# A graph-attention layer and a graph-convolution layer in one kernel: x transposed by DMA in the opening, and G as the stationary operand in layer 2

## The edit

In the opening x is loaded once, straight into its resident tile. ScalarE and VectorE split it there into 16-bit halves, and the DMA engines transpose the halves into M. The fp32 transposes on TensorE go, also those of W. The second load of x goes. TensorE projects groups 0 to 3 to h and support, then groups 4 to 7 to h alone; their support is projected between the scores of blocks 0 and 1, and its evictions are interleaved with the first exponentials and low parts. The biases are loaded broadcast.

In layer 2, G's 128 by 128 parts are stationary and AT moves, 512 rows of the output at a time, so that the aggregate comes out transposed already. It is split to 16 bits, and the linear product takes six f16 matmuls for 128 rows. The self term is put into the packed adjacency by VectorE in layer 1 (`add_diagonal`), and the row scale is applied after the linear product. The last group of 512 rows is done in two pairs of blocks, and the last two blocks share one layer-norm chain.

```diff
@@ SyncE
+            def transpose_group(g):
+                sp.wait_ge(x_high, g + 1)
+                sp.dma_start_transpose(xT[g][:, 0, :, :, :].rearrange("p r k n -> p (r k) n"), xs[g % 2][:, 0, :]
+                                       ).then_inc(xt_loaded[g], 16)
+                sp.wait_ge(x_split, g + 1)
+                sp.dma_start_transpose(xT[g][:, 1, :, :, :].rearrange("p r k n -> p (r k) n"), xs[g % 2][:, 1, :]
+                                       ).then_inc(xt_loaded[g], 16)
...
+            transpose_group(0)
+            load_group(3)
+            transpose_group(1)
...
-            sp.dma_start(x1[:, :, :], x_rows).then_inc(x1_loaded, 16)
@@ TensorE
-            transpose_group(0, 0)
...
+            def project_support(g):
+                for half in range(2):
+                    m = 2 * g + half
+                    if 2 <= m <= NG:
+                        pe.wait_ge(sup_split, m - 1)
+                    elif m == NG + 1:
+                        pe.wait_ge(e_masked, 3)
+                    elif m == NG + 2:
+                        pe.wait_ge(e_masked, W)
+                    elif m > NG + 3:
+                        pe.wait_ge(sup_split, m - 3)
+                    for r in range(2):
+                        for n, (k, s, t) in enumerate(terms):
+                            last = nc.tensor.matmul(pair_of(m)[:, r, 0:D + 1], xT[g][:, s, 2 * half + r, k, :],
+                                                    w0n16[:, t, k, :], start=(n == 0), stop=(n == len(terms) - 1))
+                    last.then_inc(sup_ready, 1)
...
+            for g in range(NG // 2):
+                project_h(g)
+                project_support(g)
+            for g in range(NG // 2, NG):
+                project_h(g)
...
             scores(0, 0, first=True)
+            for g in range(NG // 2, NG):
+                project_support(g)
             for i in range(2):
-                scores(i + 1, 1 - i)
+                scores(i + 1, 1 - i, second=(i == 0))   # waits for sup_split 2*NG-1, then 2*NG
                 product(i, i, first=(i == 0))
...
-                return nc.tensor.matmul(O[c % 2][:, :], AT8[:, c // 2, jj * P:(jj + 1) * P, c % 2], G[:, jj, :],
-                                        start=(jj == 0), stop=(jj == NB - 1))
+                for k in range(KD):
+                    for s in range(2):
+                        last = nc.tensor.matmul(
+                            HB[b][k], G[:, jj, s * D + k * P:s * D + (k + 1) * P],
+                            AT8[:, 2 * b:2 * b + 2, jj * 2 * P:(jj + 1) * 2 * P],
+                            start=(jj == 0 and s == 0), stop=(jj == NB - 1 and s == 1))
...
+            def linear(j, c):
+                if not (isinstance(j, int) and j < 2):
+                    pe.wait_ge(lin_biased, j - 1)
+                for n, (k, s, m) in enumerate((k, s, m) for k in range(KD) for s, m in ((0, 0), (0, 1), (1, 2))):
+                    last = nc.tensor.matmul(LIN[c % 2], hm16_rows[:, c // 4, s, k, c % 4 // 2, c % 2, :],
+                                            w16[:, m, :, k, :], start=(n == 0), stop=(n == 3 * KD - 1))
+                last.then_inc(lin_ready, 1)
@@ ScalarE
+            act.wait_ge(negmax_ready, 1)
+            exps(0, 0, 0)
+            high_support(4)
+            exps(0, 0, 1)
+            act.wait_ge(wt_loaded, 32)
+            high_part(0, 0, 0, first=True)
+            high_support(5)
...
@@ VectorE
+            for w in range(W):
+                low_support(NG // 2 + w)
+                if w < HW:
+                    check(1, w)
+                low_part(0, 0, w)
...
+            def add_diagonal(n):
+                dve.wait_ge(u_ready, 2 * (n + 1))
+                pair = U[:, bass.ds((n - 1) * P, 2 * P)]
+                nc.vector.tensor_tensor(pair, pair, diagonal.rearrange("p l n -> p (l n)"), ALU.add
+                                        ).then_inc(diag_added, 2)
```

More of the change, by code:

```diff
@@ L324, in store_row, with reload @@
                 sp.dma_start(dest, obuf[:, b, :]).then_inc(stored[b], 16)
[L326 to L334, removed]
+            def reload(g, c, source):
+                sp.wait_ge(ag_done, g + 1)
+                sp.sem_inc(sp_passed, 1)
+                load_transposed(c, source)
+            with sp.Fori(0, NQ - 3, 2) as g0:
+                for q in range(2):
+                    for c in range(2):
+                        reload(g0 + q, 2 * q + c, adj8[bass.ds((g0 + q) * 2 * P + (AB + c) * P, P), :])
+                    for j in range(4):
+                        store_row(4 * (g0 + q) + j, j % 2,
+                                  out_rows[bass.ds(4 * (g0 + q) + j, 1)].rearrange("a p d -> (a p) d"))
+            for j in range(NB - 4 * 2, NB):
                 store_row(j, j % 2, out_rows[j])
@@ L341, in _ @@
         def _(pe):
[L342 to L357, removed]
+            terms = [(k, s, m) for k in range(KD) for s, m in ((0, 0), (0, 1), (1, 0))]
@@ L358, in project_group, with project_h @@
+            def project_h(g):
+                pe.wait_ge(xt_loaded[g], 32)
+                if g >= 2:
+                    pe.wait_ge(h_split, g - 1)
                 for m in range(KD):
                     for n, (k, s, t) in enumerate(terms):
-                        last = nc.tensor.matmul(EB[:, m * CH:(m + 1) * CH], edge16[:, s, k, m * P:(m + 1) * P],
-                                                xT[b][:, t, k, :], start=(n == 0), stop=(n == len(terms) - 1))
+                        last = nc.tensor.matmul(E[g % 2][:, m * CH:(m + 1) * CH], edge16[:, s, k, m * P:(m + 1) * P],
+                                                xT[g][:, t, :, k, :], start=(n == 0), stop=(n == len(terms) - 1))
@@ L362, in project_group @@
                 last.then_inc(h_ready, 1)
[L364 to L374, removed]
@@ L376, in _ @@
-            transpose_group(0, 0)
[L378 to L389, removed]
-            pe.wait_ge(w_split, 2)
[L391 to L398, removed]
@@ L404, in scores @@
+            pe.wait_ge(w_split, 2)
+            for g in range(NG // 2):
[3 more added lines that the diff above has]
+                project_h(g)
+            def scores(i, b, first=False, second=False):
                 pe.wait_ge(hi_staged, i + 1)
@@ L407, in scores @@
                 for w in range(W):
-                    if first and w == 1:
-                        pe.wait_ge(h_split, NG)
-                    if first and w == 2:
+                    if first:
+                        pe.wait_ge(h_split, (NG - 1, NG, NG, NG)[w])
                         pe.wait_ge(sup_split, NG)
+                    if second:
+                        pe.wait_ge(sup_split, 2 * NG - (1, 0, 0, 0)[w])
                     if w >= NE:
@@ L443, in degrees @@
                 for t in range(NB):
-                    last = nc.tensor.matmul(HT_BANK[:, t:t + 1], colsum16[:, t * P:(t + 1) * P], ones16[:, 0:1],
+                    last = nc.tensor.matmul(DEG_BANK[:, t:t + 1], colsum16[:, t * P:(t + 1) * P], ones16[:, 0:1],
                                             start=True, stop=True)
@@ L459, in _ @@
             product(NB - 1, 1, with_degrees=True)
-            def hm_transpose(j):
-                pe.wait_ge(hm_ready, j + 1)
-                for k in range(KD):
-                    last = nc.tensor.transpose(HT_BANK[:, k * P:(k + 1) * P], hm[:, k * P:(k + 1) * P], ident[:, :])
-                last.then_inc(hmt_ready, 1)
-            def hm_linear(j, first=False):
-                pe.wait_ge(hmt_copied, j + 1)
-                if not first:
-                    pe.wait_ge(lin_biased, j)
-                for k in range(KD):
-                    last = nc.tensor.matmul(LIN_BANK[:, 0:D], hmT[:, k, :], w1T[:, k, :],
-                                            start=(k == 0), stop=(k == KD - 1))
-                last.then_inc(lin_ready, 1)
@@ new lines, in aggregate_tile, with aggregate @@
+            def aggregate_tile(b, jj):
+                for k in range(KD):
+                    for s in range(2):
+                        last = nc.tensor.matmul(
+                            HB[b][k], G[:, jj, s * D + k * P:s * D + (k + 1) * P],
+                            AT8[:, 2 * b:2 * b + 2, jj * 2 * P:(jj + 1) * 2 * P],
+                            start=(jj == 0 and s == 0), stop=(jj == NB - 1 and s == 1))
+                return last
+            def aggregate(g, b, early=False):
+                for c in range(2):
+                    pe.wait_ge(at_loaded[2 * b + c], 8 * (g - b) + 16)
+                if not early:
+                    pe.wait_ge(hb_split, 2 * (g - 1))
+                    pe.sem_inc(ag_passed, 1)
+                for jj in range(NB):
+                    last = aggregate_tile(b, jj)
+                    if jj == 6:
+                        pe.wait_ge(hb_split, 2 * g)
+                    if jj in (6, 12, 18, 24):
+                        linear(4 * (g - 1) + jj // 6 - 1, 4 * (1 - b) + jj // 6 - 1)
@@ L509, in _ @@
```

(165 more changed lines are left out.)

357 lines of the change are left out of this document (181 added, 176 removed).

## The program it belongs to

```python
def layer0(x, adj, weight, bias, node_w, edge_w):
    node_att = softmax(x @ node_w, axis=0)
    h = x @ edge_w
    e = where(adj > 0, h @ h.T, -9e15)
    edge_att = softmax(e, axis=1)
    return adj * (node_att * edge_att) @ (x @ weight) + bias

def layer1(H, adj, W, b):
    A = adj + eye(4096)
    d = A.sum(axis=0) ** -0.5
    A = d[:, None] * A * d[None, :]
    return tanh((A @ H) @ W.T + b)

x = layernorm(x + layer0(x, adj, ...))
x = layernorm(x + layer1(x, adj, ...))
```

## The kernel as it stood

| what | us |
|---|---|
| time, median of 3 runs (lowest, highest) | 1023.78 (1022.83, 1024.16) |
| time of the profiled execution | 1023.92 |
| its span in the profile | 1022.1 |
| TensorE busy (share) | 980.8 (96%) |
| VectorE busy | 768.6 (75%) |
| ScalarE busy | 616.0 (60%) |
| TensorE fp32 transposes and bias rows before 80 us | 13.5 |
| matmuls of scores, sum over the kernel | 338.6 |
| matmuls of attention times support | 613.7 |
| matmuls of layer 2's aggregation | 231.8 |

### Its profile

One profiled execution on the slowest core, in us unless ns is written; L12 is line 12 of the kernel. 1 busy time (PEld: TensorE's weight loads), 2 busy tenths in 40 slices (PEclk: granted clock), 3 DMA queues, 4 the chain that ended last, 5 costly groups with the idle time before them and its releaser, 6 DMA issues.

```text
span 1022.1 us, 17499 instructions
## 1 busy us (share of the span) xinstructions
PE 980.8 (96%) x5192; PEld 520.8 (51%) x5192; DVE 768.6 (75%) x1994; ACT 616.0 (60%) x792; POOL 161.7 (16%) x495
## 2 busy tenths in 40 slices
PE   5996999999999999999999999999899999999994
PEld 3752555555555555555555555555445555555552
DVE  1766798988988789889898898878975555555554
ACT  3566788888787878888888878788651101001010
POOL 1001121222213312132122221331120000000000
PEclk9998999999999999999999999999999999999997
DMA  5258999988999889899998899988874342433200
GB/s 195 83 165 205 248 224 205 237 223 225 241 209 250 228 206 242 218 248 224 203 237 223 226 240 210 251 226 208 186 153 79 77 98 62 97 76 78 56 21 17
DMA packets 357872, 181.51 MB, mean 178 GB/s; under 512 B 334546, under 2 KB 347604, under 8 KB 347604
## 3 DMA queue, kind: packets, MB, share of 16 engines
q1 hardware_dynamic: 357844, 181.17, 72.8%
HBM read 76.29 MB, written 20.97 MB: 95 GB/s over the span
## 4 chain that ended last, share of the span: by engine, by line
PE 91%; DVE 3%; issue 2%; ACT 2%; DMA 1%; SPq 0%; POOL 0%; ACTq 0%; DVEq 0%; POOLq 0%
PE s_E L418 31%; PE s_O L478 21%; PE s_O L431 20%; PE s_O L433 10%; PE s_E L472 3%; PE s_E L360 2%; PE s_O L368 1%; PE s_E L368 1%; PE s_E L348 1%; DVE s_junk L779 1%; PE s_E L464 1%; ACT s_negs L627 1%; ACT s_U L635 1%; DVE s_M L849 1%; SPq L307 0%
## 5 line engine op out<-in xcount | busy, mean ns | idle before, releaser
L418 PE MATMUL s_E<-s_hT,s_hI 128*128 128x512 f16 x1536 | 338.6, 380 | 9.2 <-DVE s_piecemax L837 9.2
L431 PE MATMUL s_O<-s_sup,s_PT 128*128 128x512 f16 x1024 | 334.6, 379 | 2.7 <-DMA s_PT<-s_X 2.7
L433 PE MATMUL s_O<-s_sup,s_PT 128*128 128x256 f16 x1024 | 279.1, 273 | 0.0
L418 PEld LDWEIGHTS s_E<-s_hT,s_hI 128*128 128x128 f16 x1536 | 150.5, 98 | 188.8 <-DVE s_piecemax L837 8.1
L478 PE MATMUL s_O<-s_hT,s_M 128*128 128x512 f16 x1024 | 231.8, 379 | 1.5 <-DVE s_x L940 0.8
L651 ACT ACTIVATE s_M<-s_M,s_negmax 128x1024 f32<-128x1024 f32 x128 | 145.5, 1137 | 58.4 <-DVE s_negmax L844 58.4
L779 DVE SCALAR_TENSOR_TENSOR s_junk<-s_A 128x1024 f16<-128x1024 f32 x128 | 164.3, 1284 | 0.0
L431 PEld LDWEIGHTS s_O<-s_sup,s_PT 128*128 128x128 f16 x1024 | 100.2, 98 | 123.6 <-issue 3.0
L478 PEld LDWEIGHTS s_O<-s_hT,s_M 128*128 128x128 fp8e4 x1024 | 100.0, 98 | 113.1 <-DVE s_hT L1022 2.3
L837 DVE CUSTOM_DVE_ANT_0 s_M<-s_E,s_negs 128x1024 f32<-128x1024 f32 x128 | 156.3, 1222 | 0.0
L661 ACT ACTIVATE s_M<-s_M 128x1024 f16<-128x1024 f32 x96 | 101.5, 1057 | 65.1 <-DVE s_M L849 57.7
(11 more groups left out here) (118 smaller groups left out, 736.9 us busy)
## 6 DMA issues: line engine op xcount, KB each, us to landing
s_A<-in_adj_dram SPq DMA_DIRECT2D x64, 1024.0 KB, 5.2
adj<-s_U SPq DMA_DIRECT2D x16, 1024.0 KB, 8.3
s_PT<-in_x_dram SPq DMA_DIRECT2D x8, 512.0 KB, 3.6
s_x<-in_x_dram SPq DMA_DIRECT2D x1, 4096.0 KB, 16.8
out_dram<-s_A SPq DMA_DIRECT2D x32, 128.0 KB, 1.7
s_PT<-s_M SPq DMA_TRANSPOSE x96, 4.6
s_PT<-s_X SPq DMA_TRANSPOSE x32, 4.4
s_PT<-in_L_gnn_edge_w_dram SPq DMA_DIRECT2D x1, 256.0 KB
```

Of the source, the lines that this page charges most:

```text
L418: last = nc.tensor.matmul(E[w % NE][:, half * CH:(half + 1) * CH], hI[:, b, s, k, :], hT[:, m, k, col:col + CH], start=(n == 0), stop=(n = ...
L431: nc.tensor.matmul(O[b][:, :], PT[:, w, t * P:(t + 1) * P], sup[:, j, :], start=(j == 0), stop=False)
L433: last = nc.tensor.matmul(O[b][:, 0:D], PT[:, w, PC + t * P:PC + (t + 1) * P], sup[:, j, 0:D], start=False, stop=(j == NB - 1))
```

## Timing with the edit

The edit saved 1.6% of the run time.

The changed kernel takes 1006.67 us (median of 4 runs, 1005.87 to 1009.18) against 1023.97 us for the kernel before. The ratio is 0.9835, 95% interval 0.9823 to 0.9846: faster by 17.3 us. The forecast was 998 us in a range of 988 to 1008, 26 us faster. The direction was right and the time lies inside the range, 1.3 us from its upper end, but a third of the expected gain did not come.

The account below looks back on a forecast made before the run. TensorE was taken to bound the kernel. Gains of 12 us (opening), 14 us (layer 2) and 1 us (hand-over) sum to 27 us, less 1 to 2 us held back: 998 us, range 988 to 1008.

Parts of the forecast that it names:

- 12 us from the opening: Start of layer 1: the first product starts near 90 us instead of 101.98 us, 12 us sooner.
- Layer 2, 14 us from 0.43 us on 32 blocks: Per block, 0.23 us transpose and 0.86 us fp32 product give way to six f16 matmuls, 0.66 us; saves 14 us.
- The first scores 16 us sooner, near 54 us: Opening: with x's halves transposed by DMA near 50 us, block 0's scores start near 54 instead of 70.08 us.
- The strongest rival: Opening: sixteen transposes run serially at 4.6 us each; first product near 125 us, kernel 1032 us; chance of slower 0.03.
- 4 us given back behind the first scores: Opening: moved support's evictions share ScalarE and VectorE with first exponentials, and block 1's scores wait for them; costs 4 us.
- VectorE's diagonal additions off the path: Layer 1's later blocks: they keep their pace, the additions for the self term being off the path; no time charged.
- a hand-over that may give 1 us: Between the layers: no more waiting for the last block to be read, which may give 1 us.
- 1 to 2 us held back for new waits: Whole kernel: 1 to 2 us of the summed gain held back for new waits, at no named place.

## Afterwards

### Why the prediction was right in direction and 9 us too hopeful

The measured 1006.7 us lies just inside the forecast range of 988 to 1008 us, and only because the range was wide: the forecast of 998 us was too hopeful in the opening and at the hand-over between the layers, and too sparing in what it held back. It summed 12 us from the opening, 14 us from layer 2 and 1 us from the hand-over, 27 us, less 1 to 2 us held back. The trace has 17.6 us: 9.2 from the opening, 13.7 from layer 2 with its tail, and 5.3 us lost at the hand-over.

**Main cause.** The kernel is 17.3 us faster, and most of it is layer 2. With G stationary and the linear product in f16, TensorE does 0.65 us of extra work per block of 128 rows instead of 1.09 us. The stream of aggregation matmuls went from 257.0 to 243.8 us, and with the old layer 2 put back into the new kernel the time was 1021.3 us and the stream again 257.3 us. The opening brought the first product of layer 1 forward by 9.2 us, and the hand-over from layer 1 to layer 2 gave back 5.3 us of that. What kept the kernel from 998 us is above all this hand-over: the last diagonal addition delays a store that the last transposes wait for, TensorE's clock fell in the longer idle time, and the new layer 2 needs two transposed tiles of the adjacency (AT) to begin.

**Layer 2, 14 us from 0.43 us on 32 blocks: right.** The work removed from the stream is 31 x 1.09 - 30 x 0.65 = 14.3 us; two waits near its start went as well (0.84 us for the last block of layer 1 to be read, which the prediction had named, and 0.69 us for G), and a wait of 2.5 us came: VectorE was in its layer-norm chains, 3.6 us each, four of them one after another in 14 us, and the low part that TensorE needed stood behind the last. With that low part computed ahead of the last of these chains, the wait was gone and the stream took 241.1 us; the time of 1006.5 us does not resolve the gain. Turning the operands round cost nothing: a matmul of 512 columns follows the one before it after 0.216 us in either form (24 of them from 930.77 to 935.95 us in the kernel after).

**The first scores 16 us sooner, near 54 us: right.** They started at 52.85 us, 17.2 us sooner. With all support work ahead of them they started at 62.1 us, so 7.8 us came with the transposes by DMA and the rest of the new opening, and 9.4 us from moving half of the support behind the scores. The strongest rival, sixteen transposes one after another at 4.6 us each with the last landing at 86 us, did not come about: the last four were issued 1.3 to 1.7 us apart (42.44 to 46.92 us) and the last took 3.1 us to land, at 50 us. TensorE had some waits (16.9 us of TensorE's idle time ahead of the projections, 11.8 of them before the first, as long as before).

**4 us given back behind the first scores: mis-sized, it was 8.** It was taken for the support's evictions alone. They are part of it: with all support ahead of the scores the first scores came 9.4 us later and the first product 6.4 us later, so the support between them costs 3 us net; the kernel took 1012.6 us, so putting half of the support there is worth 5 to 6 us as the queue stands. The part that was missed is a queue order. The adjacency rows of block 1 were requested behind two transposes of W, the second of which waits for VectorE. The rows landed at 73 us, and VectorE, which works in program order, stood 3.9 us for a check of them, with the low parts and support evictions behind. With the rows requested first the first product came 2.4 us sooner, and the time was 1005.6 us, a gain of 2.0 us that the intervals alone do not settle. With all support ahead the same wait was longer, 6.5 us, so the two costs overlap: they cannot be added up, and what is left of the 8 us has no run of its own.

**"VectorE's diagonal additions off the path", and a hand-over that may give 1 us: this step failed.** The hand-over cost 5.3 us. Fifteen of the sixteen additions are off the path, for the pitch of the blocks stayed at 20.76 us. The last is on it. Its result must be stored, and one queue serves, in this order, the store, the transpose of AT's first tile (issued once the store has landed), the four transposes of the last probabilities, and AT's second tile. In the kernel before the store was issued 9.7 us after the last scores began (723.99 against 714.26), now 12.4 us after (717.53 against 705.1), as VectorE adds the diagonal only behind the fourth and last masking of the block. The last product started late, after 4.9 us of idle time instead of 2.7, and ran at a granted clock of 0.50 for 6 us, which is the lower level, 1.2 GHz; that made it 3.1 us longer. The two together, 2.2 and 3.1 us, are the 5.3 us. The Trainium skill says in "TensorE: Matmul & The Clock Gate", section "What's actually happening", that the throttled clock is the default and activity releases it; the trace agrees, with the full clock back from 736.9 us on.

Taking the addition away gives back only half of it. With it moved ahead of the fourth masking, the last product ran at full clock and ended 5.2 us sooner relative to the last scores, but the stretch shortened by 2.4 us alone, since TensorE then waited 2.7 us for AT's second tile; the kernel took 1007.4 us, no gain that can be measured. The new layer 2 takes 512 rows at once, so its first matmul needs two tiles where the old one needed one. That requirement is the rest. With the old layer 2 and the early addition there was no such wait, and the kernel took 1018.3 us against 1021.3 us with the late one (2.4 us by the ratios, intervals overlapping slightly; 1.9 us in the stretch from the last scores to the aggregation). So the prediction saw the wait that went (for the last block to be read) and missed the one that came.

**1 to 2 us held back for new waits: too little.** The hand-over's 5.3 us and the wait of 2.5 us near the end are 8 us.

What stays open: no run had all three repairs together (the rows requested first, the last addition moved forward, the low part put first), and the size of each of them in time is at the edge of what 4 or 5 executions resolve, because the opening moves by itself. Nor was the late request of the rows separated from the evictions. The clock's share of the hand-over rests on single traces: after the same idle time of 4.9 to 5.0 us the last product took 14.3 us in the changed kernel, 13.8 us in the one with the low part put first, and 12.6 us in the one with the old layer 2. Whether AT's second tile could be had earlier, by other means than the order of the queue, wasn't tried.

### What to carry to other kernels

Before an operation is called off the critical path, look at its last instance too: in a steady loop there is slack of a block, at the end of a phase there is none, and everything in one in-order queue behind its result moves with it. When a matmul is turned so that it covers more rows at once, count what its first instruction needs, not only what the stream costs. And an idle stretch of TensorE is worth more than its length if the clock falls in it or behind it: 2.2 us of delay cost 5.3 us up to the end of the last product in the changed kernel, and 3.7 us in the one with the old layer 2.

### What was not expected of the hardware

The same opening differs between executions. Five profiles of kernels with the same code up to the first product (but for one small GpSimd operation on W in the two with the old layer 2) have it at 92.67, 93.32, 93.48, 95.10 and 95.31 us, and the first projection at 11.85 to 12.69 us. Part of it is the clock: in the one with 95.10 us the scores of block 1 took 12.2 instead of 10.5 us, at a granted 0.50 for their first 3 us. The time differences of 2 us sought here are of that size, which is why the traces had to decide.

The clock does not follow from the idle time alone. After 2.67 us (kernel before) and 2.69 us (the changed kernel with the diagonal added earlier) the last product ran at full clock, and so did the linear product after the wait of 2.53 us near the end of layer 2. After 2.88 us (the diagonal added earlier, with the old layer 2) the clock fell to 0.50, and it did so after only 2.03 us ahead of block 1's scores (the kernel with the low part put first). Averages such as 0.60 over a window of 2.7 us are a mixture of the two levels and no third one.

The releaser that a page names can be an onlooker. The 4.9 us ahead of the last product are put down to a VectorE instruction that ended at 730.93 us. The transpose of the probabilities was issued at 726.30 us and takes 4.5 us to land (the page's median), at nearly the same moment; with the wait shortened, the same row named the DMA. The queue's own timeline shows it.

All transposes here stand in one queue. The Trainium skill says in "DMA: Bandwidth & Descriptors", section "Silent corruption: two transposing streams in flight at once", that transposes issued from two engines must not overlap, so a second queue for AT would need a wait between them. No run here shows that.
